# Decoder block in fp32 on one core: the first layer norm of six of the eight batches moved into the first six rounds of attention

**Profile.** One profiled execution on the slowest core, in us unless ns is written; L12 is line 12 of the kernel. 1 busy time (PEld: TensorE's weight loads), 2 busy tenths in 40 slices (PEclk: granted clock), 3 DMA queues, 4 the chain that ended last, 5 costly groups with the idle time before them and its releaser, 6 DMA issues. The chain is left out here.

```text
span 2347.5 us, 38795 instructions
## 1 busy us (share of the span) xinstructions
PE 2196.5 (94%) x13202; PEld 1927.2 (82%) x13202; DVE 1393.4 (59%) x2486; ACT 987.8 (42%) x2062; POOL 461.1 (20%) x447
## 2 busy tenths in 40 slices
PE   3899999999999999998787979999999999999997
PEld 2788878888888888887566759999999999999986
DVE  6555565556555565555676745425666666665555
ACT  2444444445444454443342221214666666665110
POOL 1222222222222222222003400730000000000333
PEclk9999999999999999998698989999999999999998
DMA  7311232113321120100113442755888888887566
GB/s 279 132 49 59 72 126 90 49 58 107 107 71 49 58 89 36 36 36 0 38 57 109 150 149 92 287 206 174 284 275 276 266 285 275 278 265 262 187 215 206
DMA packets 152867, 342.60 MB, mean 146 GB/s; under 512 B 9456, under 2 KB 94064, under 8 KB 140144
## 3 DMA queue, kind: packets, MB, share of 16 engines
q1 hardware_dynamic: 142576, 308.38, 40.1%
q0 software_dynamic: 10240, 33.56, 4.2%
HBM read 248.58 MB, written 83.89 MB: 142 GB/s over the span
## 5 line engine op out<-in xcount | busy, mean ns | idle before, releaser
L77 PE MATMUL attn_bank<-weights_w,weights_xt 128*128 128x512 f32 x768 | 309.6, 403 | 13.4 <-PEq L58 7.4
L79 PE MATMUL attn_bank<-weights_w,weights_xt 128*128 128x512 f32 x768 | 302.5, 394 | 0.0
L78 PE MATMUL attn_bank<-weights_w,weights_xt 128*128 128x512 f32 x768 | 301.9, 393 | 0.0
L775 POOL TENSOR_TENSOR attn_rms<-attn_sums,all_neg_half 128x4 f32<-128x4 f32 x128 | 132.4, 1035 | 762.9 <-DVE attn_sums L641 762.9
L559 ACT ACTIVATE attn_probs<-attn_bank,attn_neg_max 128x256 f32<-128x256 f32 x256 | 119.1, 470 | 292.8 <-DVE attn_neg_max L664 292.8
L77 PE MATMUL moe_gate<-moe_hT,moe_g_w 128*128 (+1 forms) x736 | 208.1, 283 | 10.3 <-DVE moe_g_w L2104 10.3
L77 PE MATMUL moe_up<-moe_hT,moe_u_w 128*128 (+1 forms) x736 | 210.2, 286 | 0.0
L79 PE MATMUL moe_gate<-moe_hT,moe_g_w 128*128 (+1 forms) x736 | 208.3, 283 | 0.0
L78 PE MATMUL moe_gate<-moe_hT,moe_g_w 128*128 (+1 forms) x736 | 208.2, 283 | 0.0
L641 DVE TENSOR_REDUCE attn_sums<-attn_squares 128x4 f32<-128x516 f32 x128 | 88.4, 691 | 201.4 <-ACT attn_squares L539 201.0
L79 PE MATMUL moe_up<-moe_hT,moe_u_w 128*128 (+1 forms) x736 | 207.5, 282 | 0.0
(11 more groups left out here) (318 smaller groups left out, 5715.6 us busy)
## 6 DMA issues: line engine op xcount, KB each, us to landing
moe_d_raw<-in_w_down SPq DMA_DIRECT2D x48, 768.0 KB, 5.4
moe_g_raw<-in_w_gate SPq DMA_DIRECT2D x48, 704.0 KB, 5.3
moe_u_raw<-in_w_up SPq DMA_DIRECT2D x48, 704.0 KB, 4.8
moe_hT<-xt_scratch SPq DMA_DIRECT2D x32, 1024.0 KB, 5.7
weights_xt<-xt_scratch SPq DMA_DIRECT2D x31, 1024.0 KB, 6.5
slot_rows<-attn_zeros SPq DMA_DIRECT2D x24, 1024.0 KB, 8.6
moe_x_rows<-slot_rows SPq DMA_DIRECT2D x32, 512.0 KB, 5.7
slot_out<-moe_y SPq DMA_DIRECT2D x32, 512.0 KB, 6.2
```

Of the source, the lines that this page charges most:

```text
L77: nc.tensor.matmul(out, a_hi, b_lo, start=start, stop=False)
L78: nc.tensor.matmul(out, a_lo, b_hi, start=False, stop=False)
L79: return nc.tensor.matmul(out, a_hi, b_hi, start=False, stop=stop)
L775: nc.gpsimd.tensor_tensor(rms[:, n, :], sums[:, n, :], neg_half[:, 0:HG], ALU.pow).then_inc(rms_ready, 1)
```

**Timings so far.**

- time, median of three: 2352.21 us
- the profiled execution's own time: 2349.32 us
- its span: 2347.5 us
- TensorE busy over the span: 2196.5 us (94%)
- VectorE busy: 1393.4 us (59%)
- ScalarE busy: 987.8 us (42%)
- GpSimd busy: 461.1 us (20%)
- TensorE's mean granted clock: 0.976 of full

**Computes.**

```python
def _layernorm(x, axis=-1, eps=1e-05):
    m = jnp.mean(x, axis=axis, keepdims=True)
    v = jnp.var(x, axis=axis, keepdims=True)
    return (x - m) / jnp.sqrt(v + eps)
# x (8, 256, 512); 16 heads of 128
def _L0_attn_ref(x, wq, wk, wv, wo, q_scale, k_scale):
    q = jnp.einsum('bse,ehd->bshd', x, wq)
    k = jnp.einsum('bse,ehd->bshd', x, wk)
    v = jnp.einsum('bse,ehd->bshd', x, wv)
    qn = rms_norm(q, q_scale)
    kn = rms_norm(k, k_scale)
    scores = jnp.einsum('bqhd,bkhd->bhqk', qn, kn)
    attn = jax.nn.softmax(scores, axis=-1)
    out = jnp.einsum('bhqk,bkhd->bqhd', attn, v)
    return jnp.einsum('bqhd,hde->bqe', out, wo)
...
x = x + _L0_attn_ref(_layernorm(x, axis=-1), ...)
x = x + _L0_xattn_ref(_layernorm(x, axis=-1), ctx, ctx, ...)
x = x + _L0_ffn_ref(_layernorm(x, axis=-1), ...)
```

**Change tried.** The stage ahead of attention now loads, normalises, turns and splits batches 0 and 1 alone (four tiles, each with a PSUM bank of its own) and makes the statistics of batch 2. Batch 0 is written straight into `xt`; batches 0 and 1 are stored to `xt_scratch`. The splits of the two weight matrices stand between the tiles instead of behind all of them. Rounds 0 to 5 of attention each turn and split one more batch, two ahead of the round's own (round 0 batch 2, round 5 batch 7), store it tile by tile, and rounds 0 to 4 make the statistics of the batch after it. The load of the next `xt` in the queue now stands behind a wait for both stores to have landed. The zeros that clear `slot_rows` are a tile of one row that is read four times, and the semaphores of the ended stages are cleared by SyncE at the start of attention.

```diff
     def sem(self, name):
-        return self.ctx.enter_context(self.nc.semaphore(f"{self.prefix}_{name}"))
+        made = self.ctx.enter_context(self.nc.semaphore(f"{self.prefix}_{name}"))
+        self.numbers.append(made.num)
+        return made
...
-def first_layernorm(nc, x, stats, xT, xt, w, w_raw, ident, neg_half, x_dram, xt_dram, wqkv):
-
-
-
-
-    PARTS = 4
-    PT = NT // PARTS
+def first_layernorm(nc, x, stats, mean, rstd, xt, w, w_raw, ident, neg_half, x_dram, xt_dram, wqkv):
+
+    PT = 2
+    TURNED = 2 * PT
...
+        second = s.sb("second", [P, 2, EC, S], F32R)
+        flip = [s.bank(f"flip{t}") for t in range(TURNED)]
+        loaded = [s.sem(f"loaded{q}") for q in range(3)]
...
         block = s.block()
 
+        def turned(t, part):
+            dst = xt if t < PT else second
+            return dst[:, part, :, t % PT * P:(t % PT + 1) * P]
+
         @block.sync
         def _(sp):
             xv = x_dram.rearrange("b (t p) e -> p (b t) e", p=P)
-            for q in range(PARTS):
-                sp.dma_start(x[:, q * PT:(q + 1) * PT, :], xv[:, q * PT:(q + 1) * PT, :]).then_inc(loaded[q], 16)
-            for c in range(2):
-                sp.dma_start(w_raw[:, c, :], wqkv[0, c, :, :]).then_inc(raw_loaded[c], 16)
-            sp.wait_ge(lo_ready, 2)
-            sp.dma_start(xt[:, :, :, :].bitcast(F32), xT[:, :, :, 0:S].bitcast(F32)).then_inc(first_kept, 16)
-            with sp.Fori(0, B) as b:
-                sp.wait_ge(lo_ready, 2 * b + 2)
-                for part in (HI, LO):
-                    sp.dma_start(xt_dram[bass.ds(b, 1), :, part, :, :].rearrange("b p c s -> (b p) c s"),
-                                 xT[:, part, :, bass.ds(b * S, S)].bitcast(F32)).then_inc(stored, 16)
-            sp.wait_ge(first_kept, 16)
-            sp.wait_ge(stored, 16 * 2 * B)
+            for q in range(3):
+                tiles = slice(q * PT, (q + 1) * PT)
+                sp.dma_start(x[:, tiles, :], xv[:, tiles, :]).then_inc(loaded[q], 16)
+                if q < 2:
+                    sp.dma_start(w_raw[:, q, :], wqkv[0, q, :, :]).then_inc(raw_loaded[q], 16)
+            for b, turned_x in enumerate((xt, second)):
+                sp.wait_ge(lo_ready, PT * (b + 1))
+                sp.dma_start(xt_dram[b, :, :, :, :], turned_x[:, :, :, :].bitcast(F32)).then_inc(stored, 16)
+            sp.wait_ge(stored, 32)
 
         @block.vector
         def _(dve):
             def moments(q):
                 tiles = slice(q * PT, (q + 1) * PT)
                 dve.wait_ge(loaded[q], 16)
...
-                                       x[:, bass.ds(t, 1), :].rearrange("p a e -> p (a e)")).then_inc(step, 1)
-                moments_from_stats(nc, dve, stats[:, tiles, :], mean[:, tiles], half[:, tiles], var[:, tiles], LN_EPS,
+                if q > 0:
+                    dve.wait_ge(rstd_ready, q)
+                for t in range(q * PT, (q + 1) * PT):
+                    nc.vector.bn_stats(stats[:, t, :], x[:, t, :]).then_inc(step, 1)
+                moments_from_stats(nc, dve, stats[:, tiles, :], mean[:, tiles], half[:, :], var[:, :], LN_EPS,
                                    step, (PT + 6) * q + PT, var_ready)
 
             def split_lo(c):
@@ -174,80 +175,73 @@
                 nc.vector.tensor_tensor(w[:, c, LO, :], w_raw[:, c, :], w[:, c, HI, :],
                                         ALU.subtract).then_inc(w_ready, 1)
 
-            def normalise(t, k):
...
+                if t > 1:
                     dve.wait_ge(flipped, t - 1)
-                nc.vector.tensor_scalar(xn[:, k, :], x[:, bass.ds(t, 1), :].rearrange("p a e -> p (a e)"),
-                                        mean[:, bass.ds(t, 1)], rstd[:, bass.ds(t, 1)],
+                nc.vector.tensor_scalar(xn[:, t % 2, :], x[:, t, :], mean[:, t:t + 1], rstd[:, t:t + 1],
                                         ALU.subtract, ALU.mult).then_inc(xn_ready, 1)
 
-            def low(t, k):
+            def low(t):
                 dve.wait_ge(hi_ready, t + 1)
...
-                nc.vector.tensor_tensor(xT[:, LO, :, bass.ds(t * P, P)],
-                                        flip[k][:, :].rearrange("p (c n) -> p c n", c=EC),
-                                        xT[:, HI, :, bass.ds(t * P, P)], ALU.subtract).then_inc(lo_ready, 1)
-
-            def pairs(first, to):
-
-                with dve.Fori(first, to) as m:
-                    for k in range(2):
-                        normalise(2 * m + k, k)
-                        low(2 * m + (k - 2), k)
+                nc.vector.tensor_tensor(turned(t, LO), flip[t][:, :].rearrange("p (c n) -> p c n", c=EC),
+                                        turned(t, HI), ALU.subtract).then_inc(lo_ready, 1)
 
...
             moments(0)
-            dve.wait_ge(rstd_ready, 1)
-            normalise(0, 0)
-            normalise(1, 1)
-            pairs(1, PT // 2)
-            for q in range(1, PARTS):
-                moments(q)
-                dve.wait_ge(rstd_ready, q + 1)
-                pairs(q * PT // 2, (q + 1) * PT // 2)
-            low(NT - 2, 0)
-            low(NT - 1, 1)
+            normalise(0)
+            normalise(1)
+            low(0)
+            low(1)
+            moments(1)
             split_lo(0)
+            normalise(2)
+            normalise(3)
+            low(2)
+            low(3)
+            moments(2)
             split_lo(1)
 
         @block.gpsimd
         def _(pool):
-            for q in range(PARTS):
+            for q in range(3):
                 tiles = slice(q * PT, (q + 1) * PT)
                 pool.wait_ge(var_ready, q + 1)
-                nc.gpsimd.tensor_tensor(rstd[:, tiles], var[:, tiles], neg_half[:, 0:PT], ALU.pow).then_inc(
+                nc.gpsimd.tensor_tensor(rstd[:, tiles], var[:, :], neg_half[:, 0:PT], ALU.pow).then_inc(
                     rstd_ready, 1)
...
+            for t in range(TURNED):
                 pe.wait_ge(xn_ready, t + 1)
-                if not isinstance(t, int):
-                    pe.wait_ge(lo_ready, t - 1)
                 for c in range(EC):
-                    last = nc.tensor.transpose(flip[k][:, c * P:(c + 1) * P], xn[:, k, c * P:(c + 1) * P],
+                    last = nc.tensor.transpose(flip[t][:, c * P:(c + 1) * P], xn[:, t % 2, c * P:(c + 1) * P],
                                                ident[:, :])
                 last.then_inc(flipped, 1)
...
         @block.scalar
         def _(act):
-            nc.scalar.preload_act_table(ACT.Exp)
-            with act.Fori(0, NT // 2) as m:
-                for k in range(2):
-                    act.wait_ge(flipped, 2 * m + (k + 1))
-                    nc.scalar.activation(xT[:, HI, :, bass.ds(m * (2 * P) + k * P, P)],
-                                         flip[k][:, :].rearrange("p (c n) -> p c n", c=EC),
-                                         ACT.Copy).then_inc(hi_ready, 1)
-            for c in range(2):
+            def high(t):
+                act.wait_ge(flipped, t + 1)
+                nc.scalar.activation(turned(t, HI), flip[t][:, :].rearrange("p (c n) -> p c n", c=EC),
+                                     ACT.Copy).then_inc(hi_ready, 1)
+
+            def split_hi(c):
                 act.wait_ge(raw_loaded[c], 16)
                 nc.scalar.activation(w[:, c, HI, :], w_raw[:, c, :], ACT.Copy).then_inc(w_hi, 1)
 
-
-def attention(nc, x, stats, xt, w, w_raw, ident, neg_half, xt_dram, wqkv, wo, q_scale, k_scale, slot_rows):
+            nc.scalar.preload_act_table(ACT.Exp)
+            high(0)
+            high(1)
+            split_hi(0)
+            high(2)
...
@@ -273,6 +267,10 @@
         probs = s.sb("probs", [P, 2, 2, S])
         pT = s.sb("pT", [P, 2, 2, 2, S], F32R)
         oT = s.sb("oT", [P, HG, 2, S], F32R)
+        half = s.sb("half", [P, 2])
+        var = s.sb("var", [P, 2])
+        xn = s.sb("xn", [P, 2, E])
+        turned = s.sb("turned", [P, 2, EC, P], F32R)
         bank = [s.bank(f"bank{k}") for k in range(8)]
         proj_bank = bank[0:2]
...
@@ -280,6 +278,7 @@
         oT_bank = bank[5]
         flip_bank = [bank[2], bank[3], bank[6], bank[7]]
         out_bank = [bank[4], bank[6]]
+        turn_bank = [bank[7], bank[6]]
 
         xt_loaded = s.sem("xt_loaded")
...
@@ -323,8 +331,14 @@
 
 
             first()
-            body(0, 0, 0)
-            with eng.Fori(0, G - 1) as g:
+            body(0, 0, 0, ln="all")
+            with eng.Fori(1, B - 3) as b:
+                body(b, b, 0, ln="all")
+            body(B - 3, B - 3, 0, ln="turn")
+            body(B - 2, B - 2, 0, refill="qk")
+            body(B - 1, B - 1, 0, refill="v")
+            body(B, 0, 1, refill="o")
+            with eng.Fori(1, G - 1) as g:
                 with eng.Fori(1, B - 2) as b:
                     body(g * B + b, b, g)
...
@@ -353,7 +367,7 @@
         def _(sp):
             def load_raw(g, c):
 
-                if not isinstance(g, int):
+                if not isinstance(g, int) or g >= 0:
```

(181 more changed lines are left out.)

6 lines of the change are left out of this document (2 added, 4 removed).

**Forecast.** Inside attention TensorE was taken as the bound, busy 41.80 of 42 us; the stage before lay fully on the path. Sum: 2352.2 - 25.5 (shorter front) + 5.7 (transposes) + 3 (waits) = 2335.4 us, range 2327 to 2343.

**After the run.** Faster: a run takes 0.79% less time than it did.

The kernel after takes 2332.94 us (2329.11 to 2334.52) against 2351.83 us before (2351.15 to 2352.64), four runs each: 18.9 us less, a ratio of 0.9921 with a 95% interval of 0.9908 to 0.9935. The profiled execution after took 2334.52 us, with a span of 2332.8 us; before it was 2349.32 and 2347.5 us. So the two profiled executions differ by 14.8 us, 4.1 us less than the medians do.

The account below looks back on a forecast made before the run.

Parts of the forecast that it names:

- the front 25.5 us shorter: Stage ahead of attention: with half the data waited for, attention's first matmul starts near 29 us, 25.5 us sooner.
- the first rows: Start of the stage ahead of attention: the first statistics start near 6.5 us rather than 7.85.
- the step that named the end of the stage: End of the stage ahead of attention: a megabyte's store lands last, estimated at 6 us; last statistics and second split end near 27.
- The give-back in rounds 0 to 5: Attention's first six rounds: 5.7 us for TensorE's transposes plus 3 us allowed for VectorE's order and the load behind the stores.
- the price of a round: Each of six attention rounds: eight 128x128 transposes on TensorE at 0.12 us, 0.96 us, plus 0.5 us allowed.
- an allowance of 0.5 us for waits: Each of six rounds: new VectorE passes ahead of ones TensorE waits for, and next load waiting for stores; 3 us in all.
- VectorE had room for the new passes: Attention rounds: six passes of 0.7 us at most and seven small ones, about 5 us on top of 24, fit.
- The strongest way to slower: Rounds' stores in 512-byte pieces land late, `xt` loads slip, six rounds lose over 4 us each: about 2356 us; slower 0.03.

**Why the prediction was right, and where a step missed.**

The measured outcome is 18.9 us less (2351.83 to 2332.94 us, ratio 0.9921, interval 0.9908 to 0.9935); 2335 was forecast, with 2327 to 2343 as the range.

- **Main cause: the stage ahead of attention is shorter by 27.8 us, all of it on the path.** Attention's first matmul starts at 26.75 in place of 54.53 us, since twelve of the sixteen tiles are no longer normalised, turned, split and stored before it. The kernel with this front and none of the layer norm left in the rounds took 2313.61 us, and its first six rounds took 218.75 us, no longer than before the change (219.57). The forecast had the front 25.5 us shorter. Of the missing 2.3 us, the first rows came at 5.88 us, not 6.5, and the step that named the end of the stage missed: the store of the second batch was forecast to land last, 6 us after its issue, but it landed 3.8 us after it, at 25.4 us. The power that GpSimd computes for the inverse deviations of batch 2 ended last, at 26.40 us; the forecast had the last statistics and the split beside it at about 27.

- **The give-back in rounds 0 to 5 was forecast at 8.7 us and measured at 11.8 us** (230.59 us from attention's first matmul to the end of round 5, against 218.75 with the in-round work left out; against the kernel before, 219.57, it is 11.0). The step that missed is the price of a round: 0.96 us for TensorE's eight transposes plus an allowance of 0.5 us for waits. The waits were larger, 6.7 us for VectorE in rounds 1 to 5, or 1.3 us a round, and the two don't add. With the transposes alone left out, a round still took 33.74 us in place of 33.94, and those waits grew to 10.2 us. With the same work in another order, the turns and their copies on TensorE, ScalarE and VectorE behind the passes on the probabilities, a round took 32.97 us and the kernel 2322.36 us. So the order of the instructions sets the price of a round in the kernel after, 33.94 us against 31.91 without the in-round work. In the other order 1.06 us is left, about the transposes' own time; that they are what is left was not tested.

- **That VectorE had room for the new passes was true and didn't help.** The forecast gave its load as 24.01 us in a round of 42 us; 42 us is the length of the stretch that was read, and a round took 32.07 us before the change, with VectorE busy 88.35 of 160.36 us in rounds 1 to 5. After the change it is busy 108.45 of 169.35 us, 4.0 us a round more, where about 5 was forecast. The normalisation passes took 0.81 us, over the 0.7 us that was set as the most. The price came from where the new work stands: TensorE's turn stood so early that it waited for the normalised rows, and the low part of the turned rows stood ahead of the low part of the turned probabilities, which TensorE needed next. The Trainium skill ("Perfetto Trace Analysis", Optimization Strategies) advises: "When the matmul engine is idle waiting for other engines to finish their work, optimize those engines that are blocking the critical path to keep the matmul engine going." The trace agrees: the two waits named VectorE, 4.0 us for the low part of the turned probabilities and 2.7 us for the normalised rows, and the new order took 5.2 us off the first six rounds.

- **The strongest way to slower, stores that land late and hold back the load of the next batch's turned rows, did not come.** Half a megabyte from the rounds landed in 3.5 us, rounds 1 to 5 show no wait of TensorE for a DMA, and the one in round 0 was 3.6 us against 3.5 before the change.

- **A gain that was not forecast: 4.1 us in rounds 6 to 31,** mostly 0.16 us a round from a side effect. The two small tiles for the means and the inverse deviations push all attention tiles 128 bytes on. With only that push in the kernel before, a round took 31.90 us in place of 32.07; with the push taken back in the kernel after, 32.07 us again. The sixteen ordinary rounds give 2.6 of the 4.1 us. The other ten, nine in which weights are replaced and the last, give 1.5, but they took 3.1 us more in a second execution of the kernel before, so their share is not shown.

- **A loss that was not forecast: retention and the experts took 6.1 us more in the profiled execution.** The change doesn't touch them, and the cause stays open. Retention took 281.1 us at a mean granted clock of 0.91 in the kernel with the reordered turns, whose work there is that of the kernel after, and 289.0 at 0.87 in the kernel after. But it doesn't scatter evenly: it took 285.0 to 285.5 us in three executions with the old front, 288.5 to 289.0 in three with the new front and the in-round passes in their first order, and 283.9 with the new front and nothing in the rounds, so a link with the earlier stages is not ruled out. The experts took 943.3 to 946.9 us, with no such pattern. One execution of each kernel was profiled, and the two compared here differ by 4.1 us less than the medians.

So the forecast total of 2335 us, 2 us from the measured one, owes part of its closeness to luck: the gain of the front was 2.3 us and the give-back 3.1 us larger than forecast, which nearly cancel, and a gain from placement and a loss in the later stages, neither forecast, fell on top.

**What to carry to other kernels.**

Work moved from an exposed stage under a bound engine was not priced here by adding its share of that engine to an allowance for waits. Go through the order of the helper engines as well: which new pass, with what it waits for itself, stands ahead of one that the bound engine needs next, and whether there is slack for it; the bound engine's own new work may lie inside that wait. Put such passes behind the urgent ones (5.2 us of 11.8 came back by that here). And when a change adds small tiles, take the untouched loops as a control: a different length there can be a matter of placement, as here, and is then not the change's idea at work.

**What the hardware showed that I had not expected.**

- **Where tiles lie changes TensorE's pace.** 128 bytes further on for all attention tiles made a round 0.16 us (0.5%) shorter, in five executions of two kinds of kernel, with the weights `w`, the turned rows `xt` and the PSUM banks unmoved. About half of the gain lies in the 24 products a round that read the moved tile `oT`, the heads' attention output (5.68 to 5.61 us), the other half in the 72 projections, whose operands and banks didn't move (17.27 to 17.20 us). Why is open. The Trainium skill ("SBUF — State Buffer", SBUF: two separate sides) says that TensorE never waits on another engine's SBUF access; no run here shows whether such an access, or the tiles' own addresses, makes the 0.16 us.

- **GpSimd's power took 0.73 us alone and 2.67 us beside VectorE's weight split**, which subtracts one SBUF tile from another. It started 0.16 us behind the split and ended 0.55 us behind it (26.40 against 25.85 us, and likewise at the first split, 17.63 against 17.07), and the later of the two ended the front. The Trainium skill ("SBUF — State Buffer", Who interferes with whom) has the rule: a VectorE instruction with two SBUF inputs contends with a GpSimd instruction that reads SBUF, over a port pair that is an exclusive lock. The trace agrees. Setting the split elsewhere was not tried; by these rows, an estimate, it is worth about half a microsecond at each of its two places.

- **VectorE's normalisation took 0.81 us in the rounds against 0.54 us in the stage before.** In round 3 its two passes took 0.65 and 0.88 us. All twelve passes of rounds 0 to 5 started while GpSimd was multiplying the probabilities, and each ended 0.28 or 0.29 us behind it, whether it took 0.65, 0.88 or 1.31 us. The Trainium skill ("SBUF — State Buffer", Who interferes with whom) lists tensor_scalar among the operations that can take the port pair shared with GpSimd, which fits; no run here isolates it.

The groups of instructions that the 0.54 and 0.81 us come from, of the stage before the change (0 to 95 us) and of rounds 1 to 5 after it:

```profile
L180 DVE TENSOR_SCALAR ln_xn<-all_x,ln_mean,ln_rstd 128x512 f32 (+1 forms) x16 | 8.6, 543 | 7.3 <-POOL ln_rstd L216 5.6 <-PE ln_flip L226 1.7
```

```profile
L771 DVE TENSOR_SCALAR attn_xn<-all_x,weights_mean,weights_rstd 128x512 f32 (+1 forms) x10 | 8.1, 808 | 0.0
```

The later pass of round 3 beside GpSimd's multiplication, which ended at 173.37 us:

```profile
172.33 1.04 POOL L898 TENSOR_TENSOR attn_probs<-attn_probs,attn_inv_sum 128x512 f32<-128x512 f32 x1
```

```profile
172.78 0.88 DVE L771 TENSOR_SCALAR attn_xn<-all_x,weights_mean,weights_rstd 128x512 f32 x1
```
